# Comparison products cut to the tiles that can match, an earlier first pair load, 128-row biases, and the router's sums moved

## The chip, the cores and the metric

The kernel runs on one core of one Trainium2 chip. The metric is the device time of that core in microseconds. Names used: PE is TensorE, DVE is VectorE, ACT is ScalarE, POOL is GpSimd, SP is the engine that issues most DMAs.

## What is computed

An adaLN block on x of 16 batches by 256 tokens by 128 channels (4096 tokens, 32 tiles of 128). Cut to what matters:

```python
h = _layernorm(x) * (1 + ca) + sa
x = x + ga * _L0_attn_ref(h, ...)      # linear attention in chunks of 64, then a mixture of experts
h = _layernorm(x) * (1 + cb) + sb
x = x + gb * _L0_ffn_ref(h, ...)       # 128 -> 512 -> 128 with gelu

# inside _L0_attn_ref, moe:
probs = softmax(xf @ router_W + router_b); topk_probs, topk_idx = top_k(probs, 2)
for eid in range(8):
    idx = nonzero(topk_idx == eid, size=640)      # slots in token order, 640 per expert
    h = gelu(xf[tok] @ W1[eid] + b1[eid]) @ W2[eid] + b2[eid]
    out = out.at[tok].add(gate[:, None] * h)
```

The slots of an expert are filled in the order of the tokens, so the token in slot number s has a number of at least s.

## The kernel before

The work stands in three stages, and each engine has its own program written out by hand; semaphores join them.

1. **Attention and routing**, 22 software-pipelined steps, one batch of two tiles each. In step s, PE multiplies batch s, other parts of the step finish batches s-1 and s-2, and after every second batch (GROUPS; the last two batches are groups of their own) the router runs: `route_top` on DVE takes the logits out of PSUM, multiplies them by the norm (`raw`), adds the router's bias (`logit`) and takes the top two; `route_hot` makes one-hot rows (`hot`); PE turns them into positions (line 1262 on); `route_place` and `route_slots` on DVE give row numbers (`row_u`), and POOL scatters each tile twice into the slots in DRAM with an indirect DMA (line 492, 64 in all). POOL also raises the norms to the power -0.5 (lines 486, 520, 526). PE's projections start from biases that a product of ones with three bfloat16 parts of the bias rows writes into PSUM (`spread_bias`, line 1213: 3 rows by 128 columns against 3 rows of bias). The logits of a group lie in PSUM bank 7, where the output projection of attention (`ao_ps`) lies too. So PE waits for `raw_ok` before it writes there (line 1359).

2. **The experts**, 8 in a row, each with 640 slots (5 tiles, parts of 384 and 256). SP loads an expert's slots, PE multiplies up and down, ACT does the gelu, DVE adds the bias and gates (`gated`), and POOL scatters the 5 tiles into the pairs in DRAM (line 556, 40 in all). The last expert is not read back from DRAM for the first 6 token tiles (HEADT): DVE compares the token number of each slot with a row of 768 token numbers (`last_hot_rows`, line 1102), and PE multiplies these rows with the expert's output (`last_rows`, line 1447). POOL's `group_scale(0)` stands between the fourth and the fifth scatter of the last expert.

3. **The second layer norm and the feed-forward**, in 11 groups of 2 or 4 tiles (FFN). SP loads the pairs of a group (`ac`, line 463); the first three groups (HEADG) add them on DVE in `group_sum`, which then also adds PE's rows of the last expert; `group_rows` and `group_stats` follow, then POOL's `group_scale` (line 547), DVE's `group_shift` (`nmr`, line 1149), ACT's normalisation (line 683), PE's transposes (1457), up products (1467) and down products (1475), and DVE's `result`.

SP starts the first load of pairs when all scatters of experts 0 to 6 have landed.

## Time and profile before

| | us |
|---|---|
| median of 3 runs | 317.87 (317.59 to 318.27) |
| the profiled execution | 318.49 |
| span of that execution in the trace | 316.5 |
| PE busy | 275.5 (87%) |
| DVE busy | 225.7 (71%) |
| ACT busy | 173.5 (55%) |
| POOL busy | 154.7 (49%) |
| mean granted PE clock | 0.962 |

A share over the whole span mixes three stages with different limits. The chain of work that ended last is 50% PE, 18% DVE, 11% issue and 10% POOL. How the columns of a view read is said above its rows below. Line numbers are those of the kernel before.

### The profile page before, as it was taken

To read this page: it belongs to the slowest core of one execution; us is meant where nothing else is said; L and a number is where in the kernel's file an instruction comes from. 1 tells how busy PE (TensorE), PEld (TensorE's weight loads), DVE (VectorE), ACT (ScalarE), POOL (GpSimd) and SP (SyncE) were. 2 spreads that over 40 slices of the span, in tenths; PEclk is the share of its full clock that TensorE was granted. 3 is DMA by queue.
4 is the path that set the end of the run, shared out by engine and by line. 5 is a ranking of instruction groups with operands and counts; after the bars stand their busy time and mean duration, and the time that the engine had idled before them with its cause. 6 is when DMAs were issued, how large, how long until landed. Compare 5 with 4: busy or idle time off the path is not lost.

```text
span 316.5 us, 6469 instructions
## 1 busy us (share of the span) xinstructions
PE 275.5 (87%) x1950; PEld 207.5 (66%) x1950; DVE 225.7 (71%) x826; ACT 173.5 (55%) x521; POOL 154.7 (49%) x166
## 2 busy tenths in 40 slices
PE   2599989898889899956888999899998968999994
PEld 1166656576566666634675888788887766777683
DVE  4989999789999989856209654756677697565543
ACT  3458878487878786623134434244211767766551
POOL 3231228665878686868700666455757423421000
PEclk9999999689999999965999999999999799999999
DMA  6979976723334421111335244234122535121112
GB/s 169 277 196 210 247 209 187 214 105 117 132 130 152 159 80 37 45 35 51 97 102 152 78 151 129 77 106 144 54 67 88 166 90 160 51 68 33 33 35 66
DMA packets 43271, 37.19 MB, mean 118 GB/s; under 512 B 4386, under 2 KB 38710, under 8 KB 43238
## 3 DMA queue, kind: packets, MB, share of 16 engines
q1 hardware_dynamic: 35398, 28.11, 32.0%
q0 software_dynamic: 3328, 6.54, 6.1%
q10 hardware_dynamic: 4512, 2.13, 2.3%
q8 instruction: 16, 0.26, 0.4%
q14 instruction: 17, 0.14, 0.1%
HBM read 20.85 MB, written 16.33 MB: 117 GB/s over the span
## 4 chain that ended last, share of the span: by engine, by line
PE 50%; DVE 18%; issue 11%; POOL 10%; DMA 6%; ACT 3%; SPq 1%; DVEq 0%; POOLq 0%; ACTq 0%
PE ps L1475 9%; PE ps L1396 9%; PE ps L1384 9%; PE ps L1467 7%; POOL slots L492 6%; PE ps L1219 5%; DMA xs<-slots 3%; PE ps L1213 2%; ACT xh L683 1%; POOL pairs L556 1%; PE ps L1362 1%; DVE qab L966 1%; PE ps L1457 1%; DMA wmod<-in_wmod 1%; DVE topi L830 1%
## 5 line engine op out<-in xcount | busy, mean ns | idle before, releaser
L492 POOL DMA_INDIRECT slots<-xa,row_u x64 | 64.5, 1007 | 34.1 <-DVE row_u L863 18.6
L556 POOL DMA_INDIRECT pairs<-ys,slot_tok x40 | 42.0, 1051 | 42.0 <-issue 24.1
L674 ACT ACTIVATE hid<-ps,bcol 128x384 f32<-128x384 f32 x64 | 30.3, 524 | 53.2 <-PE ps L1384 52.4
L1396 PEld LDWEIGHTS ps<-w,hid 128*128 128x128 f32 x320 | 39.2, 192 | 3.2 <-issue 2.1
L1396 PE MATMUL ps<-w,hid 128*128 128x128 f32 x320 | 39.6, 275 | 1.3 <-ACT hid L674 0.7
L1384 PE MATMUL ps<-xeT,w 128*128 128x256 f32 (+1 forms) x128 | 38.8, 435 | 1.9 <-DVE xeT L1033 1.6
L1475 PEld LDWEIGHTS ps<-f,hid 128*128 128x128 f32 x256 | 32.0, 191 | 10.1 <-issue 4.8
L1475 PE MATMUL ps<-f,hid 128*128 128x128 f32 x256 | 33.4, 277 | 0.9 <-ACT hid L709 0.9
L1467 PE MATMUL ps<-hT,f 128*128 128x256 f32 (+1 forms) x88 | 33.4, 495 | 0.7 <-ACT hT L693 0.7
L1384 PEld LDWEIGHTS ps<-xeT,w 128*128 128x128 f32 x128 | 22.4, 191 | 11.4 <-issue 2.6
L709 ACT ACTIVATE hid<-ps,vec 128x256 f32<-128x256 f32 (+1 forms) x44 | 23.7, 562 | 10.3 <-PE ps L1467 10.3
L1219 PE MATMUL ps<-wkvg,hnT 128*128 128x128 f32 (+1 forms) x128 | 27.9, 366 | 0.0
L547 POOL TENSOR_TENSOR rstd<-var,power 128x2 f32<-128x2 f32 (+1 forms) x11 | 9.5, 868 | 36.7 <-DVE var L1143 36.7
L1007 DVE TENSOR_SCALAR xs<-xs 128x128 f32<-128x128 f32 x40 | 8.7, 300 | 24.4 <-DMA xs<-slots 24.4
L1219 PEld LDWEIGHTS ps<-wkvg,hnT 128*128 128x128 f32 x128 | 19.8, 208 | 6.8 <-issue 5.7
L683 ACT ACTIVATE xh<-x,nmr,rstd 128x128 f32<-128x128 f32 x32 | 13.5, 484 | 19.3 <-DVE nmr L1149 19.3
L520 POOL TENSOR_TENSOR r<-ms,power 128x2 f32<-128x2 f32 x16 | 11.9, 744 | 24.2 <-ACT junk L626 24.1
L1157 DVE TENSOR_TENSOR y<-ps,b_rows 128x256 f32<-128x256 f32 (+1 forms) x11 | 6.0, 546 | 24.1 <-PE ps L1475 24.1
L1213 PE MATMUL ps<-bias,ones 3*128 3x256 bf16 (+1 forms) x48 | 13.0, 325 | 8.3 <-DVE raw L817 5.4
L1467 PEld LDWEIGHTS ps<-hT,f 128*128 128x128 f32 x88 | 15.6, 203 | 4.7 <-issue 2.9
L1316 PE MATMUL ps<-hnT,wq 128*128 128x256 f32 x64 | 18.0, 407 | 0.0
L593 ACT ACTIVATE xhat<-x,nmr,rstd 128x128 f32<-128x128 f32 x32 | 13.9, 481 | 5.8 <-DVE nmr L750 5.8
(169 smaller groups left out, 582.9 us busy)
## 6 DMA issues: line engine op xcount, KB each, us to landing
w<-in_w SPq DMA_DIRECT2D x16, 256.0 KB, 3.7
pairs<-res SPq DMA_DIRECT2D x8, 512.0 KB
slots<-empty SPq DMA_DIRECT2D x9, 330.0 KB, 7.6
xs<-slots SPq DMA_DIRECT2D x8, 330.0 KB, 4.0
ac<-pairs SPq DMA_DIRECT2D x5, 512.0 KB, 3.9
rows<-mod_rows SPq DMA_DIRECT2D x14, 128.0 KB, 3.4
x<-in_x SPq DMA_DIRECT2D x3, 512.0 KB, 5.8
ac<-pairs SPq DMA_DIRECT2D x6, 256.0 KB, 2.7
```

Of the source, the lines that this page charges most:

```text
L492: pool.indirect_dma_start(slot_d[:, :], bass.IndirectOffsetOnAxis(row_u[:, t, k:k + 1], 0), xa[:, t, :], None, bounds_check=SLOTS - 1, oob ...
L556: pool.indirect_dma_start(pair_d[:, :], bass.IndirectOffsetOnAxis(slot_tok[q][:, t:t + 1], 0), ys[q][:, t, :], None, bounds_check=TOPK * T ...
L674: act.activation(hid[:, q, k, a:b], ps[:, 2 + 2 * (k % 2) + i, 0:b - a], ACT.Gelu, bias=bcol[:, q, k:k + 1]).then_inc(gelu_ok, 1)
L683: ins = act.activation(xh2[:, t, :], x[:, first + t, :], ACT.Identity, bias=nmr2[:, q, t:t + 1], scale=rstd2[:, q, t:t + 1])
L709: act.activation(hid2[:, q, k, 0:n], ps[:, UP_BANK[k], 0:n], ACT.Gelu, bias=vec[:, V_FB1 + k:V_FB1 + k + 1]).then_inc(gelu2_ok, 1)
L1213: pe.matmul(out, ones3[:, 0:P], bias3[:, cols].unsqueeze(1).to_broadcast([3, TPB, cols.stop - cols.start]), start=True, stop=False)
L1219: ins = pe.matmul(out[:, t, :], hnT[:, q, P * t:P * t + P], wkvg[:, cols], start=False, stop=(t == TPB - 1))
L1316: ins = pe.matmul(q_ps[:, cols], wq[:, C * i:C * i + C], hnT[:, q, :], start=True, stop=True)
L1384: pe.matmul(ps[:, 2 + 2 * (k % 2) + i, 0:b - a], w1[:, q, P * k:P * k + P], xeT[:, q, a:b], start=True, stop=True).then_inc(up_mm, 1)
L1396: ins = pe.matmul(ps[:, 6 + i, at:at + P], hid[:, q, k, P * t:P * t + P], w2[:, q, k, :], start=(k == 0), stop=(k == HB - 1))
L1467: pe.matmul(ps[:, UP_BANK[k], 0:n], f1[:, P * k:P * k + P], hT[:, q, 0:n], start=True, stop=True).then_inc(up2_mm, 1)
L1475: ins = pe.matmul(ps[:, 4 + q, P * t:P * t + P], hid2[:, q, k, P * t:P * t + P], f2[:, k, :], start=(k == 0), stop=(k == HB - 1))
```

## The change

Five edits, all in one step:

- The bias product takes 128 rows: `bias3` is 128 by 512, zero below row 3, and the ones are the 128 by 128 tile that is there already. SP waits for POOL's fill of `bias3` before it loads the three rows.
- The logits lie in bank 6 next to the positions. PE's wait for `raw_ok` is gone. DVE writes the logits with one instruction for each tile (4 in a group of two batches) from PSUM, norm and bias, in place of the two instructions on the whole group.
- `state` (line 979) stands ahead of `route_top` and `route_hot` on DVE.
- For the last expert only products with slot tile <= token tile are made: the comparisons have 768, 640, 512, 384 and 256 columns, and PE has 20 products (1, 2, 3, 4, 5, 5) where it had 30. Those of the first group wait for the first part of the expert's output alone.
- The first pair load waits for two of the five scatters of expert 6 (the next for the other three). `group_sum` is split: the sum of the first group stands between the two parts of `gated`, the rest (`group_head`) behind. POOL's `group_scale(0)` stands behind the second scatter of the last expert.

```diff
-            sp.wait_ge(added_late[0], 16 * ST)
+            sp.wait_ge(added_head, 16 * FFN[0][1])
             for g, (t, n) in enumerate(FFN):
+                if g == 1:
+                    sp.wait_ge(added_late[0], 16 * (ST - FFN[0][1]))
...
-                        if e == LAST and t == ST - 2:
+                        if e == LAST and t == 1:
                             group_scale(0)
...
-                dve.tensor_tensor(raw[:, 0:n, :], logit_ps(g), xa[:, tiles_of(g), R2:R2 + 1].to_broadcast([P, n, EXPERTS]),
-                                  ALU.mult).then_inc(raw_ok, 1)
-                dve.wait_ge(raw_ok, g + 1)
-                dve.tensor_tensor(logit[:, 0:n, :], raw[:, 0:n, :], vec[:, V_BR:V_BR + EXPERTS]..., ALU.add).then_inc(logit_ok, 1)
+                for t in range(n):
+                    tile = TPB * GROUPS[g][0] + t
+                    ins = dve.scalar_tensor_tensor(out=logit[:, t, :], in0=logit_ps(g)[:, t, :], scalar=xa[:, tile, R2:R2 + 1],
+                                                   in1=vec[:, V_BR:V_BR + EXPERTS], op0=ALU.mult, op1=ALU.add)
+                ins.then_inc(logit_ok, 1)
...
-                    dve.tensor_scalar(hot_rows[:, t, :], head_row, xs[LAST % 2][:, t, ID:ID + 1], last_gate[:, t:t + 1],
+                    dve.tensor_scalar(hot_rows[:, t, P * t:HEADT * P], head_row[:, P * t:HEADT * P], ...
...
+            last_hot_rows()
+            gated(LAST, LAST % 2, 0)
             group_sum(0)
+            gated(LAST, LAST % 2, 1)
+            group_head(0)
...
-                pe.matmul(out, ones3[:, 0:P], bias3[:, cols].unsqueeze(1).to_broadcast([3, TPB, cols.stop - cols.start]),
+                pe.matmul(out, ones[:, :], bias3[:, cols].unsqueeze(1).to_broadcast([P, TPB, cols.stop - cols.start]),
...
-                    if s - 2 in ENDS and route_bank(ENDS[s - 2]) == 7:
-                        pe.wait_ge(raw_ok, ENDS[s - 2] + 1)
...
-                    for t in range(ST):
-                        pe.wait_ge(yb_ok, 2 * LAST + (1 if P * t < SPLIT else 2))
+                    last = min(ST - 1, first + i)
+                    for t in range(last + 1):
+                        pe.wait_ge(yb_ok, 2 * LAST + (1 if g == 0 else 2))
```

In DVE's order, in a step that routes a group of two batches (`qa` is the last operation of the query, `state` the masked key-value sums, the last row the attention's residual), before:

```order
L971 TENSOR_TENSOR qa<-qab 128x256
L817 TENSOR_TENSOR raw<-ps,xa 128x32
L820 TENSOR_TENSOR logit<-raw,vec 128x32
L824 MAX top<-logit 128x8
L824 MAX top<-logit 128x8 x3
L827 TENSOR_TENSOR ldiff<-top 128x4
L830 MAX_INDEX topi<-top,logit 128x8 x4
L837 TENSOR_TENSOR hot<-konst,topi 128x64
L979 TENSOR_TENSOR state<-ps,konst 128x144
L984 TENSOR_TENSOR xa<-ps,h 128x2x128
```

And now:

```order
L972 TENSOR_TENSOR qa<-qab 128x256
L977 TENSOR_TENSOR state<-ps,konst 128x144
L820 SCALAR_TENSOR_TENSOR logit<-ps,xa,vec 128x8
L820 SCALAR_TENSOR_TENSOR logit<-ps,xa,vec 128x8 x3
L825 MAX top<-logit 128x8
L825 MAX top<-logit 128x8 x3
L828 TENSOR_TENSOR ldiff<-top 128x4
L831 MAX_INDEX topi<-top,logit 128x8 x4
L838 TENSOR_TENSOR hot<-konst,topi 128x64
L985 TENSOR_TENSOR xa<-ps,h 128x2x128
```

`state` has moved from behind the routing to ahead of it, and four small instructions stand where two stood.

In POOL's order, from the first scatter of the last expert on (`rstd` is the norm's power of a group of the feed-forward, the first that of group 0), before:

```order
L556 DMA pairs<-ys,slot_tok 8192x128
L556 DMA pairs<-ys,slot_tok 8192x128 x2
L556 DMA pairs<-ys,slot_tok 8192x128
L547 TENSOR_TENSOR rstd<-var,power 128x2
L556 DMA pairs<-ys,slot_tok 8192x128
L547 TENSOR_TENSOR rstd<-var,power 128x2
```

And now:

```order
L558 DMA pairs<-ys,slot_tok 8192x128
L558 DMA pairs<-ys,slot_tok 8192x128
L544 TENSOR_TENSOR rstd<-var,power 128x2
L558 DMA pairs<-ys,slot_tok 8192x128
L558 DMA pairs<-ys,slot_tok 8192x128
L558 DMA pairs<-ys,slot_tok 8192x128
L544 TENSOR_TENSOR rstd<-var,power 128x2
```

The power of group 0 now has three scatters behind it, where one stood, ahead of the power of group 1.

## Rows read from the trace of the kernel before

**Rows 1.** Busy time of each engine by stretch: us, length, busy (instructions), clock, DMA share, GB/s.

```profile
24.00:136.00 112.00, 100.16 (x907) 69.93 (x903) 102.29 (x408) 85.53 (x321) 69.09 (x71) 0.97 0.50 143
```

**Rows 2.** Waits (total us, times, longest), then a group: busy us, mean ns | idle before.

```profile
PE ps L1213 <- DVE raw L817: 5.4, 7, 1.7
...
L817 DVE TENSOR_TENSOR raw<-ps,xa 128x32 f32<-128x32 f32 x7 | 1.3, 186 | 1.1 <-POOL xa L526 1.0
```

**Rows 3.** Timeline of one routing step, VectorE then TensorE: start us, duration us, instruction [idle before].

```profile
118.03 0.18 DVE L817 TENSOR_TENSOR raw<-ps,xa 128x32 f32<-128x32 f32 x1
...
118.24 0.23 DVE L820 TENSOR_TENSOR logit<-raw,vec 128x32 f32<-128x32 f32 x1
...
118.50 0.37 DVE L824 MAX8 top<-logit 128x8 f32<-128x8 f32 x4
...
119.81 0.30 DVE L979 TENSOR_TENSOR state<-ps,konst 128x144 f32<-128x144 f32 x1
...
118.36 0.27 PE L1213 MATMUL ps<-bias,ones 3*128 3x256 bf16 x1 [0.59 <-DVE raw L817]
```

**Rows 4.** Timeline around the routing of the second group, VectorE then TensorE.

```profile
58.15 0.23 DVE L837 TENSOR_TENSOR hot<-konst,topi 128x64 bf16<-128x64 f32 x1
...
63.67 0.19 DVE L939 TENSOR_SCALAR den<-ps 128x32 f32<-128x32 f32 x1 [1.19 <-PE ps L1300]
...
65.58 0.88 DVE L966 SCALAR_TENSOR_TENSOR qab<-ps,vec,konst 128x256 f32<-128x256 f32 x2 [0.34 <-PE ps L1316]
...
56.88 0.26 PE L1213 MATMUL ps<-bias,ones 3*128 3x256 bf16 x1 [1.66 <-DVE raw L817]
...
58.87 0.21 PE L1262 MATMUL ps<-hot,tri 128*128 128x40 bf16 x1
...
59.98 2.93 PE L1219 MATMUL ps<-wkvg,hnT 128*128 128x128 f32 x8
```

**Rows 5.** TensorE alone by stretch: us, length, busy (instructions), granted clock, DMA share, GB/s.

```profile
58.50:61.50 3.00, 3.00 (x22) 0.50 0.40 129
...
61.50:65.00 3.50, 3.50 (x25) 0.50 0.67 205
...
246.00:249.00 3.00, 2.68 (x8) 0.50 0.83 259
```

**Rows 6.** A scatter of expert 6, then DMA issues (count, KB, us to landing).

```profile
228.86 0.97 POOL L556 DMA_INDIRECT pairs<-ys,slot_tok  x1 [0.30 <-issue]
...
ac<-pairs SPq DMA_DIRECT2D x6, 256.0 KB, 2.7
...
pairs<-ys,slot_tok POOLq DMA_INDIRECT x40, 2.2
```

**Rows 7.** Timeline of the change of stage: VectorE, then GpSimd, then TensorE.

```profile
235.97 0.42 DVE L1056 TENSOR_TENSOR yb<-ps,b_rows 128x256 f32<-128x256 f32 x1 [0.64 <-PE ps L1396]
...
236.43 0.43 DVE L1060 SCALAR_TENSOR_TENSOR ys<-slot_gate,yb 128x256 f32<-128x256 f32 x1
...
238.49 0.42 DVE L1113 TENSOR_TENSOR ysum<-ac 128x256 f32<-128x256 f32 x1 [1.64 <-DMA ac<-pairs]
...
238.95 0.42 DVE L1116 TENSOR_TENSOR ysum<-ps,ysum 128x256 f32<-128x256 f32 x1
...
241.39 0.82 POOL L547 TENSOR_TENSOR rstd<-var,power 128x2 f32<-128x2 f32 x1 [0.25 <-DVE var L1143]
...
242.41 1.24 POOL L556 DMA_INDIRECT pairs<-ys,slot_tok  x1 [0.20 <-issue]
...
244.30 0.82 POOL L547 TENSOR_TENSOR rstd<-var,power 128x2 f32<-128x2 f32 x1 [0.64 <-DVE var L1143]
...
235.77 6.97 PE L1447 MATMUL ps<-yb,xa 128*128 128x128 f32 x60
...
246.80 3.15 PE L1467 MATMUL ps<-hT,f 128*128 128x256 f32 x8
```

**Rows 8.** Comparison products by form: count | busy us, mean ns | idle before.

```profile
L1102 DVE TENSOR_SCALAR xa<-konst,xs,last_gate 128x768 f32<-128x768 f32 x5 | 3.2, 702 | 0.0
```

More of the change, by code:

```diff
@@ L150, in adaln_moe @@
         bpart = sb("bpart", [BROWS, 3, B_ALL // BROWS], BF16)
[L151 to L152 removed]
+        bias3 = sb("bias3", [P, B_ALL], BF16)
         ones = sb("ones", [P, P], BF16)
@@ L194, in adaln_moe @@
         xfT = sb("xfT", [P, SEQ])
-        raw = sb("raw", [P, PAIR, EXPERTS])
         logit = sb("logit", [P, PAIR, EXPERTS])
@@ L816, in route_top @@
                 wait(dve, topi_ok, tiles_of(g).start)
-                dve.tensor_tensor(raw[:, 0:n, :], logit_ps(g), xa[:, tiles_of(g), R2:R2 + 1].to_broadcast([P, n, EXPERTS]),
-                                  ALU.mult).then_inc(raw_ok, 1)
-                dve.wait_ge(raw_ok, g + 1)
-                dve.tensor_tensor(logit[:, 0:n, :], raw[:, 0:n, :], vec[:, V_BR:V_BR + EXPERTS].unsqueeze(1).to_broadcast([P, n, EXPERTS]),
-                                  ALU.add).then_inc(logit_ok, 1)
+                for t in range(n):
[3 more added lines that the diff above has]
+                ins.then_inc(logit_ok, 1)
                 dve.wait_ge(logit_ok, g + 1)
@@ L971, in step @@
                     dve.tensor_tensor(qa[:, :], qab[:, 0:SEQ], qab[:, SEQ:2 * SEQ], ALU.add).then_inc(qa_ok, 1)
-                if s - 3 in ENDS and live(key, 1):
-                    route_top(ENDS[s - 3])
-                    route_hot(ENDS[s - 3])
                 if live(key, 1):
@@ L980, in step @@
                                       ALU.mult).then_inc(stateA_ok, 1)
+                if s - 3 in ENDS and live(key, 1):
+                    route_top(ENDS[s - 3])
+                    route_hot(ENDS[s - 3])
                 if live(key, 2):
@@ L1101, in last_hot_rows @@
                 for t in range(ST):
-                    dve.tensor_scalar(hot_rows[:, t, :], head_row, xs[LAST % 2][:, t, ID:ID + 1], last_gate[:, t:t + 1],
+                    dve.tensor_scalar(hot_rows[:, t, P * t:HEADT * P], head_row[:, P * t:HEADT * P], xs[LAST % 2][:, t, ID:ID + 1], last_gate[:, t:t + 1],
                                       ALU.is_equal, ALU.mult).then_inc(hot_step, 1)
-            last_hot_rows()
-            for i in range(2):
-                gated(LAST, LAST % 2, i)
             def group_sum(g):
@@ L1113, in group_sum, with group_head @@
                 dve.tensor_tensor(ysum[:, q, 0:n, :], ac[:, q, 0:n, 0, :], ac[:, q, 0:n, 1, :], ALU.add).then_inc(head_step, 1)
+            def group_head(g):
+                q, n = g % 2, FFN[g][1]
                 dve.wait_ge(head_step, 2 * g + 1)
@@ L1170, in _ @@
             group_sum(1)
+            group_head(1)
             group_shift(0)
@@ L1174, in _ @@
             group_sum(2)
+            group_head(2)
             group_shift(1)
@@ L1441, in last_rows @@
                 for i in range(n):
[L1442 to L1445 removed]
+                    last = min(ST - 1, first + i)
+                    for t in range(last + 1):
+                        pe.wait_ge(yb_ok, 2 * LAST + (1 if g == 0 else 2))
                         at = P * (first + i)
[L1447 removed]
+                        ins = pe.matmul(head_ps(g)[:, i, :], hot_rows[:, t, at:at + P], yb[:, t, :], start=(t == 0), stop=(t == last))
                 ins.then_inc(head_mm, 1)
```

30 lines of the change are left out of this document (14 added, 16 removed).

## The prediction

> **What bounds the kernel now.** I read the stretches first, then the waits, then the timelines of the three places that the edits touch. In the attention stage DVE is busy for 102.3 of 112 us and PE for 100.2 [rows 1]: they hand a chain to and fro. In a step that routes, DVE runs from `den` to `o` without idling; in the next step the chain goes through PE and returns to DVE. So time comes off this stage only where it leaves DVE's run in a routing step, or PE's answer in a step for which DVE waits. The expert stage is PE's and is untouched until its last 10 us. At the change of stage it is one short chain: the last expert's output, the first load of pairs, the norms of groups 0 and 1 on DVE, their powers on POOL, ACT, PE.
>
> **The router's sums and the removed wait.** PE's wait for `raw` comes 7 times and is 5.4 us in total [rows 2]. That is not a gain of 5.4. In the usual step PE waits 0.59 us and starts the output projection at 118.36 [rows 3], but it then only gets sooner to the position products, which need `hot`, and `hot` is DVE's. DVE never waited for PE there. What counts is DVE's own row. From the start of `raw` to the first MAX8 it is 118.03 to 118.50, 0.47 us [rows 3]. No row shows the new small instruction; the nearest is MAX8 on the same 128x8, four in 0.37 us, to which the hand-over of `logit` adds about the 0.03 that stands between the end of `logit` and MAX8 [rows 3]: 0.40, so 0.07 less. At the other end, four at 0.11 with a last duration of 0.19 (that of `raw`, which reads PSUM) come to 0.55, so 0.08 more. I take 0.02 less each, 7 times: -0.15 us, between -0.5 and +0.6. In the two last groups, of one batch, POOL's row of scatters sets the end; they count nothing.
>
> Moving `state` ahead costs DVE nothing in sum, and `hot` comes later behind it by at most the 0.30 us that `state` lasts [rows 3]. The positions come as much later, but their reader on DVE is five operations further on. If that cover were short, it would cost up to 0.3 a group. Where DVE waits for POOL's norm, `state` fills the wait: `raw` idled 1.1 us in 7, 1.0 of it for that [rows 2], nearly all at one place, the second group. There `hot` stays where it is, the residual comes some 0.2 earlier, but the step's end is PE's: DVE waits 1.19 us for `den` and 0.34 for `qab` [rows 4]. PE had started late at 56.88, so its position products began at 58.87, 0.72 us after the start of `hot` at 58.15 [rows 4]. With the projection done during the wait they start right behind `hot`: its 0.23 and a hand-over, by estimate 0.15, give 58.53. That is -0.34 us, and the 0.1 that is left of the 1.1 goes too. Sum of the stage at an unchanged clock: -0.15 - 0.34 - 0.1 = -0.6 us, between +0.3 and -1.1.
>
> **Biases by 128 rows.** The columns streamed are the same, so the products themselves keep their time: 0. The fill on POOL lies in its idle time before the first norm. What may change is the clock. After the stall at 56.88 PE runs at half clock (0.50, the 1.2 GHz level) until 65.0, although it is busy in all of 58.5 to 61.5 [rows 5]; in that stretch stand two bias products, three rows high. The clock rises behind 61.5 to 65.0, in which PE was just as busy and no bias product stood. The mean of 0.97 over the stage [rows 1] leaves 0.03 x 112 / 0.5 = 6.7 us at half clock, so this is the only such stretch in it, from about 58.2 on. The projections that begin at 59.98 take 2.93 us there [rows 4]. The Trainium skill says (TensorE: Matmul & The Clock Gate, "What's actually happening") that the clock is set by how busy PE has been of late. Taken as a share of time, by that rule the number of rows would change nothing, and the case is the first rival below. The row speaks for something finer than time, since a fully busy stretch did not lift it. If full rows count for more, the clock comes back sooner; I take half of the stretch, so 61.6. What that is worth: of the projections' 2.93 us about 1.3 lie behind 61.6 and halve (-0.65), the small products behind them give by estimate -0.2, so DVE's wait of 1.19 falls by 0.85; and the wait of 0.34 for `qab` goes. Together -1.2 us. If the clock did not fall at all, the whole of 1.19 and 0.34 would go, with the -0.34 above in it, and the start of the kernel could win about as much. I take -1.2, with 0 and -2.2 as the ends.
>
> **Cut comparisons.** Five of 768 columns take 702 ns each, 3.2 us busy [rows 8]. A third of the columns goes, about 0.9 us. DVE then waits for PE anyway before the expert's output, so the gain is 0. PE loses 10 of 30 products: 6.97 x 10/30 = 2.3 us [rows 7], and the first group has 3 where it had 10. PE would be free at about 240.4 instead of 242.7, but what it has to do next comes from POOL.
>
> **Earlier load.** The second scatter of expert 6 starts at 228.86; with 2.2 us to landing, and 2.7 for the load [rows 6], the pairs are there at about 234.2, against 238.49, where DVE had waited 1.64 us [rows 7]. `group_sum` then fits into the 0.64 us in which DVE waits for the second part of the down products; if the load were over 1.5 us later it would hold that part up. `group_head` starts 0.35 behind the start of `ys` at 236.43: 236.78, against 238.95. From there to POOL's power of group 0 it was 241.39 - 238.95 = 2.44: now 239.22, done at 240.04, where it was 242.21. So group 0 gains 2.2 us.
>
> But then POOL has three scatters before the power of group 1. They take 0.20, three durations, two gaps of 0.30 and 0.20 again: 240.04 + 1.0 + 3d. With d = 0.97 [rows 6] it is 243.95, with 1.24 (the one behind the power, [rows 7]) 244.76, and I take 1.05, nearer to the first as that is the undisturbed one: 244.2. Before, it was 244.30, released by DVE's `var` [rows 7]. DVE, ACT and PE all go on only with group 1 (PE's third up product of group 0 stands behind the transposes of group 1), so of 2.2 us 0.1 is left: -0.1, between -0.35 and +0.5. Against it stands PE's idle time, now 2.3 us longer. The 3.15 us for eight instructions at 246.80 [rows 7] are at half clock already [rows 5]; if as much work again runs so, it costs 1.6 us. I take +0.2.
>
> **Sum.** -0.6 - 1.2 - 0.1 + 0.2 = -1.7 us on 318.49, the time of the profiled execution (its span of 316.5 and 2.0 around it). That execution stands 0.6 above the median of 317.87, so the median should come to 316.2.
>
> **Rivals.**
> - *The clock goes by busy time, and the height of a product is nothing to it.* For it: the stall behind which it fell remains nearly as long, only later. Against: the fully busy stretch at 0.50. Without the -1.2 it is -0.5: 317.4. (By the sentence of the Trainium skill's page on TensorE's clock gate this is the case to expect.)
> - *The end is slower: POOL holds.* At the change of stage the power of group 1 waits behind scatters of 1.24 us each (+0.5), and PE, idle for longer, runs as much work again at half clock (+1.6). With the -0.6 of attention this is +1.5: 319.4, and half of it 318.6. It decides once that power starts later than 244.9 of the old time scale. For it: 0.1 us of margin by my own sum. Against: the scatters behind were 0.97 or little more.
> - *Gains in attention are not carried.* In two steps POOL has eight scatters at 0.97 + 0.30 [rows 6] and three powers of about 0.8 [rows 7], 12.6 us, of the 14 that a pair of batches takes (112/8, [rows 1]); if this chain is the later one, what DVE gains is waited for. That gives -0.2: 317.7.
>
> **How the numbers follow.** My forecast has 0.45, the clock by busy time 0.30, not carried 0.10, slower 0.15. About 0.2% (0.64 us) is what a measurement of this kernel can tell from no change. Faster by more than that (below 317.23): nearly all of the first and 0.6 of the second, since -0.5 lies beside the limit, give 0.60; within it 0.25; slower 0.15. The forecast's own range is 314.9 to 317.0. The range over the cases goes from 314.7 (the clock never falls) to 318.3, which leaves out the worse part of the slower case.
>
> **What would show it.** Right: the positions of the second group start about 0.4 behind the start of `hot`; the low clock near 58 ends earlier or is not there; no PE wait on DVE before the output projection; the four logit instructions take 0.4 to 0.5 us together; DVE's first sum of pairs lies between the two parts of the last expert; POOL's second power starts within 0.4 us of where it was, and DVE waits some 2 us for it. Wrong: two steps far from the second group take over 0.2 us more or less than before, DVE waits for positions or for the first load, or the stage from 246 on takes longer at half clock.

## The result, and the profile after

The changed kernel takes 315.4 us (median of 20 runs, 314.0 to 317.5), the kernel before 318.5 us beside it (20 runs, 314.5 to 323.8). The ratio is 0.9945 with a 95% interval of 0.9923 to 0.9967: 1.75 us faster, between 1.1 and 2.4. Runs more than 1.5% above the fastest of their kernel, six of those before and none of the changed kernel, are left out of ratios but not of medians, so the two medians lie 3.1 us apart. The forecast was 316.2 us and -1.7 us, so by the ratio the sum came out. Its terms did not: some are off by more than their bounds or missing, and they cancel, which is luck. The profiled execution of the changed kernel took 317.09 us (span 315.1, mean granted clock 0.962), against 318.49 before. It is one of the longer executions of that kernel, 1.7 us above its median.

**A step that routes.** The DVE timeline of the changed kernel, columns start, duration, engine, line, operation; it answers to [rows 3]:

```profile
115.40 0.30 DVE L977 TENSOR_TENSOR state<-ps,konst 128x144 f32<-128x144 f32 x1
115.62 0.61 DVE L820 SCALAR_TENSOR_TENSOR logit<-ps,xa,vec 128x8 f32<-128x8 f32 x4
116.27 0.37 DVE L825 MAX8 top<-logit 128x8 f32<-128x8 f32 x4
...
117.43 0.23 DVE L838 TENSOR_TENSOR hot<-konst,topi 128x64 bf16<-128x64 f32 x1
117.58 0.42 DVE L985 TENSOR_TENSOR xa<-ps,h 128x256 f32<-128x256 f32 x1
```

From the first `logit` to MAX8 it is 0.65 us, where it was 0.47: the four small instructions cost 0.18 us more, not 0.02 less.

**The bias products.** First PE's weight loads (PEld) and products in the kernel before, just behind the positions of a routing step, then the same place in the changed kernel:

```profile
105.81 0.11 PEld L1213 LDWEIGHTS ps<-bias,ones 3*128 3x128 bf16 x2
106.23 0.74 PEld L1219 LDWEIGHTS ps<-wkvg,hnT 128*128 128x128 f32 x6 [0.32 <-issue]
...
105.81 0.49 PE L1213 MATMUL ps<-bias,ones 3*128 3x256 bf16 x2
```

```profile
103.61 0.12 PEld L1220 LDWEIGHTS ps<-bias,ones 128*128 128x128 bf16 x2
103.74 0.85 PEld L1226 LDWEIGHTS ps<-wkvg,hnT 128*128 128x128 f32 x6
...
103.63 0.49 PE L1220 MATMUL ps<-bias,ones 128*128 128x256 bf16 x2
103.95 1.47 PE L1226 MATMUL ps<-wkvg,hnT 128*128 128x128 f32 x8
```

The bias products themselves last 0.49 us in both, as forecast. But before, the weights of the product behind them are loaded only at 106.23, 0.42 us after the first bias product began; the weight loader stands idle for 0.32 us that no semaphore explains ("issue"). Now that load starts at 103.74, while the bias products still run, and the projections start 0.32 us after the first bias product. Ahead of the output projection, behind a single bias product, the next product starts after 0.12 us instead of 0.20.

**The waits.** PE's largest wait now; it answers to [rows 2]:

```profile
PE ps L1269 <- DVE hot L838: 12.3, 9, 1.9
```

The wait for `raw` is gone. PE now waits for `hot`, directly ahead of the position products, and longer in sum: 12.3 us, where before it was 5.4 for `raw` and 3.2 for `hot`. In the usual step this costs nothing: DVE does not wait for the positions.

**The clock near 58.** The windows of PE (columns: stretch and its length, busy time, granted clock, share and rate of DMA), first the one before the stretch of [rows 5] in the kernel before, then the changed kernel:

```profile
55.00:58.00 3.00, 1.34 (x13) 1.00 1.01 318
```

```profile
55.00:58.00 3.00, 1.25 (x14) 1.00 1.03 299
58.00:61.00 3.00, 2.09 (x24) 1.00 0.55 179
61.00:64.00 3.00, 2.51 (x30) 1.00 0.66 242
```

PE idles here as much as before, and the clock stays at 1.00, the 2.4 GHz level.

**The change of stage.** POOL, DVE and PE of the changed kernel, against [rows 7]:

```profile
236.12 0.83 POOL L544 TENSOR_TENSOR rstd<-var,power 128x2 f32<-128x2 f32 x1 [0.71 <-DVE var L1144]
237.15 1.24 POOL L558 DMA_INDIRECT pairs<-ys,slot_tok  x1 [0.20 <-issue]
238.70 0.97 POOL L558 DMA_INDIRECT pairs<-ys,slot_tok  x1 [0.30 <-issue]
239.97 0.97 POOL L558 DMA_INDIRECT pairs<-ys,slot_tok  x1 [0.30 <-issue]
240.96 0.74 POOL L544 TENSOR_TENSOR rstd<-var,power 128x2 f32<-128x2 f32 x1
...
241.73 0.16 DVE L1150 SCALAR_TENSOR_TENSOR nmr<-mv,rstd 128x2 f32<-128x2 f32 x1 [2.00 <-POOL rstd L544]
...
242.91 0.69 PE L1461 MATMUL ps<-konst,xh 128*128 128x128 f32 x2 [2.51 <-ACT xh L684]
243.39 3.62 PE L1471 MATMUL ps<-hT,f 128*128 128x256 f32 x8
246.80 1.85 PE L1479 MATMUL ps<-f,hid 128*128 128x128 f32 x8
```

DVE's variance of group 1 was there at 238.95, and its power on POOL starts at 240.96, behind three scatters. DVE waits 2.00 us for it and PE 2.51. Behind that PE runs at half clock, and a second such stretch comes at 259:

```profile
240.00:244.00 4.00, 1.49 (x6) 0.70 0.17 35
244.00:248.00 4.00, 4.00 (x14) 0.50 0.68 206
...
256.00:260.00 4.00, 1.88 (x11) 0.84 0.35 96
260.00:264.00 4.00, 4.00 (x16) 0.74 0.34 81
```

To compare this end between kernels I use one distance: from the first comparison product on PE to DVE's last `y` of the feed-forward. It is 235.77 to 312.90, 77.13 us, before, and 232.69 to 311.44, 78.75 us, now. The change of stage and what follows take 1.6 us more in these two executions, and all of the gain was made ahead of it. One execution is a rough measure of this distance: in the five profiled kernels with the old end it is 76.74 to 77.66 us, in the three with the new end and no further edit 77.58 to 78.91.

For attention I use the start of `row_u` on DVE of the first, second, third, fifth, sixth and seventh group; between the fifth and sixth lie two steps of the steady pattern. The runs named below the second line are the experiments, so that all stand in one place:

| kernel | 1st | 2nd | 3rd | 5th | 6th | 7th | 5th to 6th |
|---|---|---|---|---|---|---|---|
| before | 44.28 | 60.86 | 77.43 | 107.16 | 121.73 | 135.58 | 14.57 |
| changed | 43.81 | 60.37 | 75.26 | 104.93 | 119.27 | 133.00 | 14.34 |
| biases only | 43.69 | 59.87 | 74.63 | 104.70 | 118.91 | 132.40 | 14.21 |
| router's part only | 44.15 | 60.32 | 75.44 | 106.14 | 120.88 | 135.00 | 14.74 |
| end only | 45.14 | 61.32 | 76.86 | 106.59 | 121.18 | 135.04 | 14.59 |
| bank only | 44.20 | 60.38 | 75.30 | 105.05 | 119.62 | 133.49 | 14.57 |
| changed, two sums | 43.63 | 59.62 | 74.36 | 103.65 | 117.89 | 131.42 | 14.24 |

### The profile page after: what moved, and what is told of

It reads as the page before. It is cut to its first block, busy times and chain, and to the rows that moved or that the text cites. A ratio compares the mean times of both kernels' runs of the same rounds, so it can differ in the third digit from the quotient of the medians.

```text
span 315.1 us, 6424 instructions
## 1 busy us (share of the span) xinstructions
PE 266.6 (85%) x1930; PEld 205.8 (65%) x1930; DVE 225.2 (71%) x840; ACT 173.5 (55%) x521; POOL 155.5 (49%) x166
## 4 chain that ended last, share of the span: by engine, by line
PE 42%; DVE 26%; issue 13%; POOL 10%; DMA 4%; ACT 3%; DVEq 0%; SPq 0%; POOLq 0%; ACTq 0%
PE ps L1401 9%; PE ps L1479 9%; PE ps L1389 8%; PE ps L1471 8%; POOL slots L489 6%; DMA xs<-slots 3%; DVE stat L731 2%; DVE kab L931 2%; DVE qab L967 2%; PE ps L1461 2%; ACT xh L684 2%; DVE topi L831 1%; POOL pairs L558 1%; DVE h L892 1%; DVE logit L820 1%
## 5 line engine op out<-in xcount | busy, mean ns | idle before, releaser
L1479 PEld LDWEIGHTS ps<-f,hid 128*128 128x128 f32 x256 | 33.8, 200 | 10.4 <-issue 4.8
L1479 PE MATMUL ps<-f,hid 128*128 128x128 f32 x256 | 35.0, 286 | 0.9 <-ACT hid L710 0.9
L1471 PE MATMUL ps<-hT,f 128*128 128x256 f32 (+1 forms) x88 | 34.3, 507 | 0.7 <-ACT hT L694 0.7
L1008 DVE TENSOR_SCALAR xs<-xs 128x128 f32<-128x128 f32 x40 | 8.7, 294 | 23.4 <-DMA xs<-slots 23.4
L1226 PE MATMUL ps<-wkvg,hnT 128*128 128x128 f32 (+1 forms) x128 | 24.9, 339 | 0.0
L1057 DVE TENSOR_TENSOR yb<-ps,b_rows 128x384 f32<-128x384 f32 (+1 forms) x16 | 7.8, 489 | 13.6 <-PE ps L1401 13.6
```

The source lines that it names most:

```text
L1226: ins = pe.matmul(out[:, t, :], hnT[:, q, P * t:P * t + P], wkvg[:, cols], start=False, stop=(t == TPB - 1))
L1471: pe.matmul(ps[:, UP_BANK[k], 0:n], f1[:, P * k:P * k + P], hT[:, q, 0:n], start=True, stop=True).then_inc(up2_mm, 1)
L1479: ins = pe.matmul(ps[:, 4 + q, P * t:P * t + P], hid2[:, q, k, P * t:P * t + P], f2[:, k, :], start=(k == 0), stop=(k == HB - 1))
```

## The experiments

All were timed in five rounds beside the kernel before (317.8 to 318.1 us). Ratios are to that kernel.

### One part of the change at a time

**Biases only** (on the kernel before):

```diff
-                pe.matmul(out, ones3[:, 0:P], bias3[:, cols]... [3, TPB, ...
+                pe.matmul(out, ones[:, :], bias3[:, cols]... [P, TPB, ...
```

> Only the bias products by 128 rows; everything else as before. The trace of the changed kernel shows 0.33 us from the start of a bias product of the projections to the next product where it was 0.42, and 0.12 instead of 0.20 ahead of the output projection. Theory A (the bias products carry the gain of the attention stage, though the router's sums cost 0.18 us more in each of 7 groups): the row numbers come 0.4 us sooner for every two steps, the last scatter of attention at about 155.0 (157.5 before), and the kernel is faster than before by 2 to 3 us. Theory B (the prediction's own: the product keeps its time, only the stretch at half clock near 58 ends sooner): two steps take 14.57 us as before, gain 0.5 to 1.2 us, all of it near 58. Theory C (the gain of attention came from the wait that was taken away): no gain here, 0 to 0.3 us.

Measured: 315.59 us, 0.9942 (0.9910 to 0.9974). Two steps take 14.21 us, 0.36 less than before, the last scatter of attention starts at 154.82, 2.7 us sooner than before. Theory A holds for the attention stage, and by the medians (2.35 us) for the total; by the ratio the gain is 1.8 us. The profiled execution, the longest of its twelve, loses 1.45 us of it again in the expert stage, with the clock at 0.63 from 164 to 168 behind a wait of 1.18 us for the slots. The half-clock stretch near 58 did not go; it only came sooner, and there is another at 86 to 89 (granted clock 0.59), behind a wait of 1.22 us for `raw`:

```profile
55.00:58.00 3.00, 2.13 (x12) 0.63 1.01 270
58.00:61.00 3.00, 3.00 (x38) 0.80 0.50 169
```

**The router's part only:**

```diff
-                dve.tensor_tensor(raw..., ALU.mult); wait raw_ok; dve.tensor_tensor(logit..., ALU.add)
+                for t in range(n):
+                    ins = dve.scalar_tensor_tensor(out=logit[:, t, :], in0=logit_ps(g)[:, t, :], ...)
...
-                        pe.wait_ge(raw_ok, ENDS[s - 2] + 1)
```

> Only the router's part: logits in the other bank, PE's wait gone, state ahead, four small instructions instead of two on the whole group. Theory A (four small instructions take 0.65 us to the first MAX8 instead of 0.47): two steps take 0.2 us longer than the 14.57 of before, and the kernel is 0.5 to 1.0 us slower than before, if the second group gives back 0.4. Theory B (the prediction's): 0.6 us faster at an unchanged clock. Theory C (the removed wait is what lifted the clock near 58): no stretch at half clock at 58 and 2 us faster.

Measured: 317.44 us, 1.0007 (0.9976 to 1.0039). Two steps take 14.74 us, 0.17 more, as theory A had it; in DVE's timeline of that kernel the first MAX8 again stands 0.65 us behind the first of the four:

```profile
117.22 0.62 DVE L815 SCALAR_TENSOR_TENSOR logit<-ps,xa,vec 128x8 f32<-128x8 f32 x4
117.87 0.37 DVE L820 MAX8 top<-logit 128x8 f32<-128x8 f32 x4
```

Part of theory C holds too: no half clock near 58, with biases of 3 rows. But PE runs at half clock later, behind a wait of 0.87 us for `hot` at 73.50, in a kernel that has no wait for `raw`:

```profile
74.00:75.00 1.00, 1.00 (x6) 0.72 0.24 72
75.00:76.00 1.00, 1.00 (x5) 0.50 0.00 0
76.00:77.00 1.00, 1.00 (x6) 0.50 0.47 151
```

From the third to the fifth group it takes 30.70 us where bank only takes 29.75; twice 0.17 of that is the four instructions, and some 0.6 is left for this stretch. Neither C's 2 us faster came nor A's 0.5 to 1.0 slower.

**The changed kernel with two instructions for the sums:**

```diff
-                for t in range(n):
-                    ins = dve.scalar_tensor_tensor(out=logit[:, t, :], ...)
+                dve.tensor_tensor(raw[:, 0:n, :], logit_ps(g), xa[...R2...], ALU.mult).then_inc(raw_ok, 1)
+                dve.wait_ge(raw_ok, g + 1)
+                dve.tensor_tensor(logit[:, 0:n, :], raw[:, 0:n, :], vec[...], ALU.add).then_inc(logit_ok, 1)
```

> The changed kernel with the router's sums as two instructions on the whole group again (a buffer in between), the logits still in the other bank and state still ahead. Theory A: each of 7 groups gets back 0.18 us, so 1.0 to 1.3 us less than the changed kernel, 314.2. Theory B (DVE's row in a routing step is waited for elsewhere, so its length does not count): equal to the changed kernel within 0.3 us.

Measured: 314.06 us, 0.9895 (0.9855 to 0.9934), 1.3 us below the changed kernel by the medians, 1.6 by the ratios. Its DVE timeline:

```profile
114.42 0.18 DVE L819 TENSOR_TENSOR raw<-ps,xa 128x32 f32<-128x32 f32 x1
114.63 0.19 DVE L822 TENSOR_TENSOR logit<-raw,vec 128x32 f32<-128x32 f32 x1
114.86 0.37 DVE L826 MAX8 top<-logit 128x8 f32<-128x8 f32 x4
```

0.44 us to the first MAX8 instead of 0.65. That is theory A: what DVE loses in a routing step is lost in full, by the medians and within what the ratios can tell (their intervals overlap a little).

**The end only** (cut comparisons and products, earlier first load, split sum, POOL's power behind the second scatter, on the kernel before):

```diff
-                        if e == LAST and t == ST - 2:
+                        if e == LAST and t == 1:
                             group_scale(0)
```

> Only the cut comparisons and products, the earlier first pair load, the split sum and POOL's power behind the second scatter; attention and router as before. Theory A (what group 0 gains is lost to the three scatters ahead of the power of group 1, and PE's longer idling costs work at half clock): POOL's second power starts within 0.4 us of 244.3, up products at 246 to 250 run at half clock, and the kernel is 0 to 2 us slower than before. Theory B (the prediction's sum for this part): within 0.3 us of before. Theory C (this part carries gain of its own): over 0.5 us faster.

Measured: 319.35 us, 1.0037 (1.0000 to 1.0074). Theory A: it costs, by the ratio 1.2 us with an interval that touches 0. From the first comparison product to the last `y` it is 78.91 us against 77.13. POOL's second power comes 8.26 us behind that product, where it was 8.53, so the mechanism behind group 0 and 1 is as forecast; what is lost goes with the clock. PE's windows of this kernel:

```profile
244.00:252.00 8.00, 7.11 (x28) 0.57 0.50 164
252.00:260.00 8.00, 6.58 (x44) 1.00 0.30 82
260.00:268.00 8.00, 6.96 (x31) 0.79 0.50 153
```

Before, the first of them stood at 0.79 and the others at 1.00.

**The bank only** (the logits in bank 6, PE's wait gone, nothing else):

```diff
-            return {len(GROUPS) - 2: 2, len(GROUPS) - 1: 1}.get(g, 7)
+            return {len(GROUPS) - 2: 2, len(GROUPS) - 1: 1}.get(g, 6)
...
-                    if s - 2 in ENDS and route_bank(ENDS[s - 2]) == 7:
-                        pe.wait_ge(raw_ok, ENDS[s - 2] + 1)
```

> The kernel before, with only the logits moved to the other bank and PE's wait for raw gone; biases of 3 rows, two instructions for the sums, state behind the routing, old change of stage. So far the three profiled kernels with that wait show a stretch at half clock between 55 and 65, and the seven without it none, one of these with biases of 3 rows. Theory A (the wait is what brings that stretch, and elsewhere it costs nothing): no half clock between 55 and 65, two steps far from it still 14.57 us, total 1 to 2 us below before. Theory B (the rows of the bias products or state ahead kept the clock up): the stretch is there, within 0.6 us of before.

Measured: 316.73 us, 0.9983 (0.9946 to 1.0019). Two steps take exactly 14.57 us, and there is no half clock near 58:

```profile
55.00:58.00 3.00, 1.93 (x21) 1.00 0.99 304
58.00:61.00 3.00, 2.30 (x22) 1.00 0.65 214
```

Theory A, though its 1 to 2 us is only in the median (1.2), not in the ratio (0.5, which the measurement cannot tell from nothing). From the second to the third group it is 14.92 us where the profiled execution before had 16.57. Of the fourteen kernels profiled in all, one execution each, the three with the wait for `raw` (before, biases only, end only) have half clock between 55 and 65, and the eleven without it none there; the router's part alone has it at 74 to 78 without that wait. What the stretch costs from the second to the third group varies from one execution to the next: 1.6 us before, 0.6 in the kernel with the end only (15.54 us), nothing in the one with the biases only (14.76).

**All of attention's part, the end as before:**

```diff
+                pe.matmul(out, ones[:, :], bias3[:, cols]... [P, TPB, ...
...
-                        pe.wait_ge(raw_ok, ENDS[s - 2] + 1)
...
-                if s - 3 in ENDS and live(key, 1):
-                    route_top(ENDS[s - 3])
-                    route_hot(ENDS[s - 3])
                 if live(key, 1):
...
                     dve.tensor_tensor(state[:, 0:2, :], ...)
+                if s - 3 in ENDS and live(key, 1):
+                    route_top(ENDS[s - 3])
+                    route_hot(ENDS[s - 3])
```

> The kernel before with the biases by 128 rows, the logits in the other bank, the wait gone and state ahead, but the sums still two instructions and the whole change of stage as before (all comparisons, late first load, POOL's power behind the fourth scatter). Theory A (the parts add up: the edits at the change of stage cost what they cost alone, 1.2 us): 312.5 to 313.5 us, less than the 314.06 of the kernel with them. Theory B (their loss stands only beside the slower attention): equal to 314.06 within 0.3, or slower than it.

Measured: 313.60 us, 0.9864 (0.9833 to 0.9894). That is 0.1 above the range of theory A, and by the medians 0.5 us below the same kernel with the new end (314.06), beyond theory B but inside the spread of either (313.1 to 314.1 and 312.3 to 314.8). In the two profiles the ends are equal: 77.62 and 77.58 us. So the loss of 1.2 us at the end does not show beside the faster attention. How long the half clock holds differs between executions, and between nothing and 1.2 us these runs do not settle what the new end costs.

### The change of stage, worked on

**POOL's power of group 1 ahead of the last scatter** (on the kernel with two sums):

```diff
+                        if e == LAST and t == 3:
+                            group_scale(1)
```

> The kernel with the sums as two instructions (314.06 us), and POOL's power of group 1 moved ahead of the last scatter (behind the fourth) of the last expert. Theory A (the power of group 1, done by DVE's variance at 236.36 and started only at 238.36 behind three scatters, is what the change of stage waits for): it starts at about 237.2, DVE's wait of 2.00 us falls to 0.8, group 1's normalisation comes 1.2 us sooner, and 0.5 to 1.5 us come off the total, as PE also idles for less. Theory B (the load of group 3, which waits for the last scatter, then 0.8 us later, takes its place): within 0.3 us of 314.06.

Measured: 314.06 us, 0.9882 (0.9848 to 0.9915): the same median. DVE waits 0.72 us instead of 2.00 for the power, as theory A said, and then 3.10 us for the sum of group 3's pairs, as theory B said. In POOL's timeline of the kernel with both this edit and a shorter fill (below), where the two waits are 0.73 and 3.03 us, the wait can be read, and behind it that of PE:

```profile
239.15 1.25 POOL L559 DMA_INDIRECT pairs<-ys,slot_tok  x1 [0.19 <-issue]
...
244.24 0.72 POOL L538 TENSOR_TENSOR ysum<-ac 128x256 f32<-128x256 f32 x1 [2.47 <-DMA ac<-pairs]
...
250.28 0.69 PE L1464 MATMUL ps<-konst,xh 128*128 128x128 f32 x2 [3.18 <-ACT xh L687]
```

The load of group 3 waits for the last scatter of all. A power in front of that scatter holds the load back.

**Unused products where PE idles** (on the kernel with two sums; nothing reads them):

```diff
+                    if k == 2 and g == 0:
+                        pe.wait_ge(head_step, 2 * HEADG)
+                        for i in range(11):
+                            pe.matmul(ps[:, 7, 0:512], ones[:, :], bias3[:, :], start=True, stop=True)
```

> The kernel with the sums as two instructions (314.06 us), and 11 products of ones by the bias rows (512 columns, 128 rows), of which nothing is used, ahead of PE's transposes of group 1, where PE idles for 2.51 us. Theory A (PE's idling is what brings the half clock of the stretch behind it, and costs 1.2 us in the first sum of group 0): the stretch at 0.50 behind 240 goes, eight up products take 1.9 instead of 3.62 us, DVE's first output sum comes 1.0 to 1.5 us sooner, and the total falls by 0.5 to 1.5 us. Theory B (the feed-forward is DVE's, ACT's and the loads', and PE's clock is not felt at the end): the stretch goes but the total stays within 0.3 us. Theory C: the fill itself delays the transposes, slower by up to 1 us.

Measured: 312.89 us, 0.9844 (0.9813 to 0.9875), 1.2 us less by the medians, though the intervals of the two ratios overlap. PE's timeline:

```profile
238.19 2.54 PE L1494 MATMUL ps<-bias,ones 128*128 128x512 bf16 x11
...
241.13 2.03 PE L1472 MATMUL ps<-hT,f 128*128 128x256 f32 x8
```

Theory A: the same eight up products take 2.03 us where they took 3.62 without the fill, in the changed kernel and in the one with two sums alike. The granted clock stays at 1.00 from 236 to 252, and the distance to the last `y` falls from 77.58 to 76.41.

**The fill with the old end** (4 unused products ahead of the transposes of group 0, 3 ahead of those of group 1):

```diff
+            for i in range(4):
+                pe.matmul(ps[:, 5, 0:512], ones[:, :], bias3[:, :], start=True, stop=True)
             transpose_group(0)
```

> The kernel with all of the gains of attention and the old change of stage (313.6 us; all 30 comparison products, late first load, POOL's power behind the fourth scatter), with 4 unused products ahead of PE's transposes of group 0 and 3 ahead of those of group 1. Theory A (at the change of stage only PE's clock counts, not the earlier load and the cut products): the stretch at half clock behind 240 goes and the total is 312.3 to 312.9, no more than the 312.89 of the kernel with the new change of stage and the fill. Theory B (the new change of stage gains when the clock is kept): 0.5 us or more above 312.89.

Measured: 313.10 us, 0.9873 (0.9830 to 0.9915). The distance to the last `y` is 76.57 us, against 76.41 with the new end. With the clock kept, the early load and the ten products saved gain 0.2 us together, which is less than kernels with the same end differ by. By the profile this is theory A; the median lies 0.2 above the range of A and 0.3 below that of B. The ratios, each against its own runs of before, stand 0.9 us apart, but their intervals overlap by nearly half, so B is not ruled out.

**Both, the power ahead and a shorter fill:**

```diff
+                        if e == LAST and t == 3:
+                            group_scale(1)
...
+                        for i in range(6):
+                            pe.matmul(ps[:, 7, 0:512], ones[:, :], bias3[:, :], start=True, stop=True)
```

> The kernel with the sums as two instructions (314.06 us), with both of the last edits: POOL's power of group 1 ahead of the last scatter, and 6 unused products in the 1.3 us that PE then idles. Theory A: the gains of both edits add up in part, since the fill then has less to save: 1.5 to 2.5 us less, 311.6 to 312.6 us. Theory B (group 3's load or DVE takes over): no more than the better of the two alone.

Measured: 314.35 us, 0.9873 (0.9838 to 0.9908). Theory B: with the power ahead, group 3's load ends the wait (the rows above), and the fill's gain is lost in PE's 3.18 us.

**POOL's sum behind DVE's `nmr`** (on the kernel with the fill). It started from DVE, POOL and PE of that kernel:

```profile
252.08 1.23 DVE L1151 SCALAR_TENSOR_TENSOR nmr<-mv,rstd 128x4 f32<-128x4 f32 x1
...
251.93 1.35 POOL L538 TENSOR_TENSOR ysum<-ac 128x512 f32<-128x512 f32 x1
...
255.09 0.65 PE L1462 MATMUL ps<-konst,xh 128*128 128x128 f32 x4 [2.12 <-ACT xh L685]
```

An instruction on 128x4 elements takes 1.23 us and ends when POOL's does.

```diff
                 wait(pool, ga_step, g - 1)
+                pool.wait_ge(nmr2_ok, g)
```

> The kernel with the sums as two instructions and the 11 unused products (312.89 us); added: POOL starts the sum of the pairs of a group only when DVE has made nmr of the group before. In it nmr of group 4 takes 1.23 us at 252.08, beside POOL's sum of 1.35 us at 251.93, where nmr alone takes 0.16, and PE then idles 2.12 us. Theory A (DVE's small instruction stands still while POOL's sum runs, and the chain to PE goes through it): nmr of group 4 takes under 0.3 us, PE's idling of 2.12 falls to about 1.1, total 0.5 to 1.0 us less. Theory B (the later sum on POOL holds DVE's next rows and gives it back): within 0.3 us of 312.89.

Measured: 312.52 us, 0.9853 (0.9812 to 0.9893). `nmr` takes 0.15 us, but DVE waits 1.48 us for the sum of group 4, so the distance falls by 0.87, to 75.54. Theory A holds for `nmr`. The total lies between the two: the median is 0.4 us below the kernel with the fill, where B allowed 0.3 and A wanted 0.5 or more, and the ratios do not tell the two kernels apart.

With the wait from group 5 on only:

```diff
+                if g > 4:
+                    pool.wait_ge(nmr2_ok, g)
```

> The kernel with the sums as two instructions and the 11 unused products (312.89 us); POOL's sum of the pairs waits for nmr of the group before from group 5 on only. With that wait on group 4 too, its sum on POOL started 0.85 us later and DVE waited 1.48 us for it, which gave back most of the gain. Theory A: nmr of group 4 takes 0.16 us, DVE does not wait for the sum of group 4, PE starts the transposes of group 4 about 1.0 us sooner after the comparison products than without the wait (24.4 us before, from 230.65 to 255.09), total 311.6 to 312.2 us. Theory B (DVE then waits for the sum of group 5, 1.1 us later): within 0.3 us of the 312.52 with the wait everywhere.

Measured: 312.36 us, 0.9833 (0.9789 to 0.9878). DVE, POOL and PE:

```profile
253.53 0.15 DVE L1153 SCALAR_TENSOR_TENSOR nmr<-mv,rstd 128x4 f32<-128x4 f32 x1
255.15 0.69 DVE L1130 TENSOR_TENSOR ysum<-ysum,ga_rows 128x512 f32<-128x512 f32 x1 [1.47 <-POOL ysum L540]
...
253.85 1.27 POOL L540 TENSOR_TENSOR ysum<-ac 128x512 f32<-128x512 f32 x1 [0.45 <-DVE nmr L1153]
...
255.47 0.66 PE L1464 MATMUL ps<-konst,xh 128*128 128x128 f32 x4 [1.05 <-ACT xh L687]
```

PE waits 1.05 us instead of 2.12, the transposes of group 4 start 23.4 us behind the first comparison product (24.4 with the fill alone), and the distance is 74.99. By the profile this is theory A. By the time it is not decided: the median is 0.2 above its range and within 0.2 of the kernel with the wait everywhere, where theory B put it, and DVE waits for the sum of group 5 as B said. This kernel has the lowest median and the lowest ratio of all, 3.0 us below the changed kernel by the medians and 5.3 below the one before by the ratio, but the ratios do not tell it from the one with the wait everywhere or from the fill alone.

## Why the sum was right and the terms were not

**The router's sums, forecast -0.15, measured +1.3.** The step that failed is the price of the four small instructions. I took MAX8 on the same 128x8 as the nearest row, 0.37 us for four. Each of the four lasts 0.215 us and they follow each other at (0.61 - 0.215)/3 = 0.132 us, where MAX8, which lasts 0.15, follows at 0.073. Even the upper bound of 0.55 to MAX8 was below the 0.65. For the duration the difference is what they read: MAX8 reads SBUF, the new ones read PSUM, and the same operation on as many elements in SBUF lasts 0.15 us like MAX8, in DVE's timeline of the kernel before:

```profile
59.43 0.15 DVE L750 SCALAR_TENSOR_TENSOR nmr<-mean,rstd 128x8 f32<-128x8 f32 x1
```

For the distance from one to the next no row shows this operation from SBUF back to back, so there it is argued. Of the rows at hand only `raw` [rows 3] reads PSUM, and it should have been the neighbour for every one of the four. The Trainium skill (VectorE: DVE Perf Modes, "The TRN2 errata") has 120 cycles at 0.96 GHz for an instruction that reads PSUM and 58 for one that reads SBUF, each plus the number of elements; by estimate from these, 8 elements come to 0.133 and 0.069 us. The trace agrees for the distances, 0.132 and 0.073, and not for the durations, 0.215 and 0.15.

**Biases by 128 rows, the products themselves, forecast 0, measured about -2.** This is the step that carries the result, and I had it at nothing. The columns streamed are the same and so are the durations; what changed is when the next weights are loaded. In the durations of PE's products this does not show. It shows in the weight loads, as 0.32 us of idling that no wait explains, and I had not read them. Where the end of a step is PE's answer it counts in full: before, `xa` and `den` of the step that does not route waited 0.33 and 0.15 us for PE, and now neither waits. Two steps got 0.36 us shorter by this edit alone (biases only); of the 0.48 that the two waits make, 0.12 did not arrive, and where it went is not shown. From the kernel with the bank only to the one with all of attention's part and the old end (which has `state` ahead too) the seventh group comes 2.1 us sooner (133.49 and 131.41). The Trainium skill (TensorE: Matmul & The Clock Gate, "Step-by-step: what each phase is for") says that the row count of the weights does not matter for the time of their load, and that a load is pulled ahead of running products if their row groups do not conflict or if it goes to the background buffer. The first holds here (0.11 and 0.12 us for two loads). Of the second the trace shows that a load of 128 rows behind a product of 3 rows is not pulled ahead, and behind one of 128 rows it is. Why is not shown by a run. That the height of the products brings the gain is shown, as biases only changes nothing else but the fill of their rows.

**The clock near 58, forecast -1.2 by the height of the bias products, and -0.34 for the positions.** That the stretch would end sooner or go was right, the size too (16.57 to 14.92 us from the second to the third group, -1.65, in one execution). The reason was wrong. With 128 rows and the wait the stretch is there; with 3 rows and no wait it is not. So the height of the products is not what decides it near 58, and the wait for `raw` is what goes with it there (the logits' bank moved in every run without it, so the two are not separated). But the wait is not needed for such a stretch: the router's part alone has one at 74 to 78, behind a wait for `hot`. What in the idling lowers the clock I cannot say: PE is busy for 1.34 of 3 us ahead of it before, and for 1.25 in the changed kernel, where the clock stays. The first rival, the clock by busy time, had the stretch remain; it did not, so its 317.4 fell. But the trace does not refute it as a rule for the clock, and no run separates how much PE does from when. The size of the gain in the medians is smaller than in the profile, at most 1.2 us (bank only).

**`state` ahead, forecast at no cost.** Router's part only against bank only is +0.17 us for two steps, which the four instructions explain alone. Right.

**The removed wait, not 5.4 us.** Right: bank only leaves two steps at 14.57 us.

**Cut comparisons, forecast 0.** Right: DVE waits for PE ahead of `yb` with 1.33 us, and with the clock kept the new end is 0.2 us better in all. DVE's five comparisons take 2.54 us instead of 3.19, 0.65 less and not the 0.9 of the forecast, which the longer wait takes up.

**Earlier load and POOL's order, forecast -0.1.** The first power came at 236.12, group 0 gained, and the second power stands 8.27 us behind the first comparison product, before 8.53: -0.26 against -0.1. Right, and DVE waits the 2 us that were forecast. The pairs of the first load were there when DVE came for them at 232.18. (The forecast's 228.86, 2.2 and 2.7 make 233.8 and not 234.2; nothing hung on it.)

**Longer half clock at the end, forecast +0.2, with +1.6 as the far end; measured +1.9 in this execution.** 1.6 us more in all for the end, with 0.26 gained ahead. In the kernel with the end only it is +1.8, in the one with two sums +0.5. The mechanism was named and its size taken too small. I had priced one stretch; in this execution there are two, and the second, behind PE's wait of 2.12 us at 258.73, is not in the forecast at all. The same wait stands in the kernel before at 260.93 and in the one with two sums at 255.71, with no half clock right behind it, and with the old end biases only and bank only have half clock there (0.57 and 0.64 from 260 to 264). So this second stretch is not the new end's own, and of the 1.6 us a part belongs to the execution.

**The end is slower (a rival).** Of its two parts the clock's came, with about the 1.6 us that it gave. POOL's did not: its sign was a second power later than 244.9, and on the old scale that power came at 244.04. Its total of 318.6 or more did not come, as attention gained more than the 0.6 us that it was given.

**Not carried (a rival).** What DVE gained in attention arrived at the last scatter of that stage: 157.54 before, 155.23 now, 153.04 with two sums. It fell.

**The expert stage, forecast untouched.** From the last scatter of attention to the first comparison product it is 78.23 us before and 77.46 now, and 77.00 to 79.68 over all profiled kernels, although only its last 10 us are touched by any of the edits. Before, PE waits for the slots of an expert near 199:

```profile
199.28 1.02 PE L1372 MATMUL ps<-konst,xs 128*128 128x128 f32 x5 [0.90 <-DVE xs L1007]
```

At this place the wait is also in the kernel with the router's part only (0.72 us) and in none of the other profiles. Several of those wait at about 164 instead: 1.18 us in biases only and 0.75 in bank only, the two in which the stage is longest, with half clock behind the wait in both. What brings these waits was not tried, so the -0.8 us here is not a gain that the change can be shown to make.

**The sum by the two profiles.** At the seventh group -2.6 us, which the table takes apart: -2.1 from before to bank only (the wait gone, and with it the clock near 58), -2.1 from there to the kernel with two sums and 128 rows (the weight loads, with `state` ahead), and +1.6 from there to the changed kernel (the four instructions; seven times 0.18 would be 1.3). At the last scatter of attention it is -2.3, in the expert stage -0.8, at the end +1.6: -1.5 at DVE's last `y`, as the spans have it (-1.4). The forecast of -1.7 stood on -0.6, -1.2, -0.1 and +0.2. Of these only the clock near 58 and POOL's order came out near their size. A weight-load gain that was not in it and two losses that were priced too low offset each other by luck.

## What to carry to other kernels

Price a new small instruction by one that reads the same memory, and price the distance to the next one, not its duration: 0.132 us from PSUM and 0.073 from SBUF here. When the shape of a product changes, look at the weight loads in the trace and not only at the products. Idling there that no semaphore explains may be time that can be had. And before work is taken off PE, see how long it then idles and what it runs next: here the products behind the idling ran at half clock, and 11 products that compute nothing were worth 1.2 us by the medians. A single profiled execution places such stretches, but the kernels here show that it does not give their size to better than about 1 us.

## What the runs showed of the hardware

- Behind products with 3 rows of weights the next 128-row weight load starts after them (0.42 us from the first of two to the next product), behind products with 128 rows during them (0.32 to 0.33 us).
- A DVE instruction on 128x4 elements from two SBUF operands stood for 1.23 us beside POOL's sum of 1.35 us, and took 0.15 us when POOL waited. The Trainium skill (SBUF — State Buffer, "SBUF: two separate sides") says that POOL and a DVE instruction with two SBUF inputs share ports under a lock that is held for the whole instruction; the trace agrees, as `nmr` ends with POOL's sum (253.31 and 253.28).
- The first scatter behind a power on POOL takes 1.24 or 1.25 us at the change of stage in all of these kernels, the others of the last expert 0.97 to 1.20. A power is not the only cause: a scatter of expert 6 behind another scatter took 1.25 us too (at 230.13 before).
- The granted clock fell or stayed after idling of nearly the same length, 1.66 us before and 1.90 us in the changed kernel, so the length of the last wait alone does not decide it. Behind a wait of 0.87 us (router's part only) it fell as well.
